# Moving the first half's mixes and receptances of channel mixing into the end of the second recurrence

**Trace summary.** The page is one execution under the profiler, slowest core; times in us unless marked ns, Lnnn a source line. Parts: engine busy times, 40 slices in busy tenths (PEclk is TensorE's granted clock), DMA queues, the critical chain, the costliest instruction groups (busy, mean ns, idle before and its releaser), DMA issues.

```text
span 3250.9 us, 43824 instructions
## 1 busy us (share of the span) xinstructions
PE 3082.3 (95%) x16648; PEld 2570.6 (79%) x16648; DVE 1358.9 (42%) x3056; ACT 1114.3 (34%) x2492; POOL 1008.2 (31%) x938
## 2 busy tenths in 40 slices
PE   6899888899999999999999999999899999998999
PEld 3555556898988888888888989888778877777887
DVE  5784876433333333333333323333411255553134
ACT  2333335333223222332232222233233355554332
POOL 4564553223113122232121221132244233345420
PEclk8898898999999999999999999999999999988999
DMA  6554641343122122122121121121011210111132
GB/s 212 184 181 157 193 147 55 117 139 108 55 73 100 71 77 84 63 78 74 71 90 71 71 85 57 72 102 59 35 59 45 80 39 29 43 36 55 52 113 89
DMA packets 96119, 285.93 MB, mean 88 GB/s; under 512 B 8280, under 2 KB 54872, under 8 KB 87080
## 3 DMA queue, kind: packets, MB, share of 16 engines
q1 hardware_dynamic: 95432, 282.44, 25.3%
q10 hardware_dynamic: 480, 0.69, 0.1%
HBM read 260.94 MB, written 22.15 MB: 87 GB/s over the span
## 4 chain that ended last, share of the span: by engine, by line
PE 77%; POOL 6%; DVE 6%; ACT 5%; issue 4%; DMA 2%; POOLq 0%; SPq 0%; ACTq 0%; DVEq 0%
PE bank L179 22%; PE bank L180 21%; PE bank L181 21%; PE bank L1790 5%; POOL W_lo L219 3%; PE bank L1775 2%; PE bank L2384 2%; DMA W_raw<-in_weights 2%; ACT W_hi L210 1%; PE bank L634 1%; DVE max L1983 1%; ACT prob L1872 1%; POOL y L1214 1%; PE bank L2398 1%; POOL x L1214 1%
## 5 line engine op out<-in xcount | busy, mean ns | idle before, releaser
L2064 POOL TENSOR_SCALAR prob<-prob,inverse 112x376 f32<-112x376 f32 x256 | 144.2, 583 | 1286.3 <-DVE inverse L1989 1286.3
L219 POOL TENSOR_TENSOR W_lo<-W_raw,W_hi 128x1024 fp32r<-128x1024 f32 x138 | 330.1, 2415 | 161.7 <-ACT W_hi L210 158.1
L179 PE MATMUL bank<-ctx_hi,W_hi 128*128 128x376 f32 x1024 | 353.5, 345 | 4.3 <-DVE K_lo L261 2.8
L261 DVE SCALAR_TENSOR_TENSOR K_lo<-bank,vectors,K_hi 128x375 fp32r<-128x375 f32 (+1 forms) x288 | 172.9, 606 | 411.1 <-ACT K_hi L252 411.1
L180 PE MATMUL bank<-ctx_lo,W_hi 128*128 128x376 f32 x1024 | 343.4, 335 | 0.0
L181 PE MATMUL bank<-ctx_hi,W_lo 128*128 128x376 f32 x1024 | 342.8, 335 | 0.0
L179 PE MATMUL bank<-act_hi,W_hi 128*128 128x448 f32 x800 | 319.4, 399 | 9.8 <-DVEq L338 5.6
L180 PE MATMUL bank<-act_lo,W_hi 128*128 128x448 f32 x800 | 299.0, 374 | 0.0
L1936 DVE TENSOR_TENSOR V<-bank,bv 128x512 f32<-128x512 f32 x168 | 116.2, 692 | 437.1 <-PE bank L1790 236.1
L181 PE MATMUL bank<-act_hi,W_lo 128*128 128x448 f32 x800 | 298.6, 373 | 0.0
L1872 ACT ACTIVATE prob<-bank,minus 112x376 f32<-112x376 f32 x256 | 143.7, 574 | 433.4 <-DVE minus L1986 433.4
(11 more groups left out here) (259 smaller groups left out, 6380.6 us busy)
## 6 DMA issues: line engine op xcount, KB each, us to landing
W_raw<-in_weights SPq DMA_DIRECT2D x69, 1024.0 KB, 4.9
ctx_hi<-ctx_split SPq DMA_DIRECT2D x64, 752.0 KB, 4.3
ctx_lo<-ctx_split SPq DMA_DIRECT2D x64, 752.0 KB, 5.8
v_spread<-v_rows SPq DMA_DIRECT2D x128, 224.0 KB
att<-in_ctxT SPq DMA_DIRECT2D x16, 376.0 KB, 5.3
ctx_split<-W_hi SPq DMA_DIRECT2D x16, 376.0 KB, 3.9
ctx_split<-W_lo SPq DMA_DIRECT2D x16, 376.0 KB, 4.9
W_hi<-ctx_split SPq DMA_DIRECT2D x32, 188.0 KB, 4.1
```

Source lines behind the costliest of these rows:

```text
L179: nc.tensor.matmul(dst, left[0], right[0], start=first, stop=False)
L219: pool.tensor_tensor(k.Wl[:, slot, cs, :], k.Wraw[:, cs, :], k.Wh[:, slot, cs, :].bitcast(F32), ALU.subtract).then_inc(*k.w_low.now((n, i)))
L261: dve.scalar_tensor_tensor(out=low, in0=src, scalar=bias, in1=high.bitcast(F32), op0=ALU.add, op1=ALU.subtract).then_inc(*k.banks.draining ...
L2064: pool.tensor_scalar(k.Pm[:, h, :], k.Pm[:, h, :], k.rsum[:, h:h + 1], 1.0, ALU.mult, ALU.mult).then_inc(*k.prob_done.now((n, h)))
```

**Starting point.**

| what | value |
|---|---|
| time, median of 3 | 3248.79 us (3243.31 to 3250.49) |
| the profiled execution's own time | 3252.24 us |
| span of the profiled execution | 3250.9 us |
| PE busy | 3082.3 us (95%), 16648 matmuls |
| DVE busy | 1358.9 us (42%) |
| ACT busy | 1114.3 us (34%) |
| POOL busy | 1008.2 us (31%) |
| granted TensorE clock, mean | 0.968 |
| chain that ended last | PE 77%, POOL 6%, DVE 6%, ACT 5%, issue 4%, DMA 2% |

**Computes.**

```python
att = ((a4 - m) * jax.lax.rsqrt(var + EPS)).reshape(b, l, E) * gn_w + gn_b
x = x + att * g @ Wo.T
xn2 = _ln(x, ln2_w, ln2_b)
sx2 = _token_shift(xn2, state[:, i0])
xk = xn2 + sx2 * ffn_maa_k
xr = xn2 + sx2 * ffn_maa_r
rr = jax.nn.sigmoid(xr @ ffn_Wr.T)
kk = jnp.square(jax.nn.relu(xk @ ffn_Wk.T))
x = x + rr * (kk @ ffn_Wv.T)
return x
```

**Patch.** The first half's mixes for receptance (four chunks, xm r) and for the keys (xm k) and its four receptances move from the start of channel mixing into the tail of the second recurrence, between the tail's own steps on PE, ACT and DVE. The weights fk and fv are split there too, before the stage end. The residual's addition of the second half's output moves behind the stage end. In channel mixing the keys of half 0 come first, the norm's turns of half 1 stand around the values of half 0, the receptances of half 1 come after these values, and the splits of the first cross-attention's k and q are put later on GpSimd, k before q. Banks, weight slots and tiles are assigned anew, with separate tiles for the half-0 data that now outlive the stage end. The number and sizes of the products stay as they were. The core of the diff:

```diff
-         + ["fv", "q1_0", "k1_0", "o1_0"] + [f"{w}1_{g}" for g in range(1, G) for w in ("qko" if g < MADE else "qkvo")] + UNIQUE[UNIQUE.index("q2_0"):])
+         + ["fv", "k1_0", "q1_0", "o1_0"] + [f"{w}1_{g}" for g in range(1, G) for w in ("qko" if g < MADE else "qkvo")] + UNIQUE[UNIQUE.index("q2_0"):])
...
-SLOT = ([0, 1, 0, 2, 1, 0, 1, 1, 0] + [2] * (MADE - 1) + [0, 1, 0, 1]
-        + [2, 3, 0, 1] + [(n + 2) % NSLOT for n in range(len(ORDER) - ORDER.index("q1_1"))])
+SLOT = ([0, 1, 0, 2, 1, 0, 1, 1, 0] + [2] * (MADE - 1) + [0, 1, 0, 2]
+        + [3, 1, 0, 2] + [(n + 3) % NSLOT for n in range(len(ORDER) - ORDER.index("q1_1"))])
...
     k.banks.rotate([("out", half, i) for i in range(HB)], [3, 4, 0, 1] if half else [3, 4, 7])
+    if half:
+        for c in range(C):
+            k.banks.use(("xm", "r", 0, c), (6, 2)[c % 2], True)
+        for b in range(HB):
+            k.banks.use(("rr", b), (5, 2)[b % 2])
+        for c in range(C):
+            k.banks.use(("xm", "k", 0, c), 6, True)
...
     pe_out_chunks(k, 1, 1, range(C - 1))
     pe_out_chunks(k, 1, 2, range(C - 1))
+    pe_out_chunks(k, 1, 3, range(C - 1))
     pe_variance(k, 1, C - 1)
-    pe_out_chunks(k, 1, 3, range(C - 1))
+    pe.wait_ge(*k.outer_done[1, 63])
+    pe_receptance(k, 0)
     pe_spread_root(k, 1, C - 1)
+    pe_receptance(k, 1)
+    pe_receptance(k, 2)
     for i in range(HB):
         pe_out_chunks(k, 1, i, range(C - 1, C))
+    pe_receptance(k, 3)
...
+    for c in range(3):
+        act_xm(k, "r", 0, c)
     act_square(k, 1, C - 1)
+    act_xm(k, "r", 0, 3)
+    act_split_weight(k, W_FFN["fk"])
     act_root(k, 1, C - 1)
+    act_xm(k, "k", 0, 0)
+    act_xm(k, "k", 0, 1)
     act_gated(k, 1, C - 1)
+    act_xm(k, "k", 0, 2)
+    act.wait_ge(*k.outer_done[1, 63])
+    act_receptance(k, 0)
+    act_xm(k, "k", 0, 3)
+    act_receptance(k, 1)
+    act_split_weight(k, W_FFN["fv"])
+    act_receptance(k, 2)
...
-    return k.row if (ln, half) == ("ln1", 0) and i % 2 else k.Z
+    return {("ln1", 0): k.row, ("ln2", 1): k.Z2}.get((ln, half), k.Z) if i % 2 else k.Z
...
+    if n >= 3 * HB:
+        return {0: Z_ORDER[n - 1], 1: None}.get(i, Z_ORDER[n - 2])
...
+    dve_xm(k, "r", 0, 0)
+    dve.wait_ge(*k.scan_done[1, 63])
+    dve_xm(k, "r", 0, 1)
     dve_att(k, 1, C - 1)
+    dve_xm_low(k, "r", 0, 0)
+    dve_xm(k, "r", 0, 2)
     dve_centre(k, 1, C - 1)
+    dve_xm_low(k, "r", 0, 1)
+    dve_xm(k, "r", 0, 3)
+    dve_xm_low(k, "r", 0, 2)
+    dve_xm_low(k, "r", 0, 3)
+    dve_xm(k, "k", 0, 0)
     dve_variance(k, 1, C - 1)
+    dve_xm_low(k, "k", 0, 0)
+    dve_xm(k, "k", 0, 1)
     dve_scale(k, 1, C - 1)
     dve_gated(k, 1, C - 1)
-    dve_rwkv_out(k, 1)
+    dve_xm_low(k, "k", 0, 1)
+    dve_xm(k, "k", 0, 2)
+    dve_xm_low(k, "k", 0, 2)
+    dve_xm(k, "k", 0, 3)
+    dve_xm_low(k, "k", 0, 3)
...
+    pool_split_weight(k, W_FFN["fk"])
     pool_gated(k, 1, C - 1)
+    pool_split_weight(k, W_FFN["fv"])
...
     sp_load_weight(k, W_FFN["fk"])
+    sp_load_weight(k, W_FFN["fv"])
...
+        return (k.Hh[:, c, HALF:NT], k.Hl[:, c, HALF:NT]) if x == "k" else (k.kh[:, c, :], k.kl[:, c, :])
+    return (k.xkh[:, c, :], k.xkl[:, c, :]) if x == "k" else (k.Hh[:, c, 0:HALF], k.Hl[:, c, 0:HALF])
+
+def batch_of(k, x, b, c):
+
+    high, low = xm_to(k, x, b // HB, c)
+    return high[:, columns(b % HB)], low[:, columns(b % HB)]
+
+def receptance(k, b):
+    return k.rr0[:, b, :] if b < 3 else k.rr[:, b - 3, :]
...
 def pe_ffn(k):
-    pe_receptance(k, 0)
-    pe_receptance(k, 1)
-    for i in range(HB):
-        pe_norm_turn(k, "ln2", 1, i)
-    pe_receptance(k, 2)
-    pe_receptance(k, 3)
     for o in range(C):
         pe_ffn_keys(k, 0, o)
-    for b in range(HB, B):
-        pe_receptance(k, b)
-    for b in range(HB):
+    pe_norm_turn(k, "ln2", 1, 0)
+    pe_norm_turn(k, "ln2", 1, 1)
+    pe_ffn_values(k, 0)
+    pe_norm_turn(k, "ln2", 1, 2)
+    pe_norm_turn(k, "ln2", 1, 3)
+    for b in range(1, HB):
         pe_ffn_values(k, b)
         if b >= 2:
             pe_first_turn(k, b - 2)
+    for b in range(HB, B):
+        pe_receptance(k, b)
+        if b < 6:
+            pe_first_turn(k, b - 2)
...
 def act_ffn(k):
-    for c in range(C):
-        act_xm(k, "r", 0, c)
-    act_split_weight(k, W_FFN["fk"])
-    act_receptance(k, 0)
-    act_receptance(k, 1)
-    for c in range(C):
-        act_xm(k, "k", 0, c)
-    for i in range(HB):
-        act_norm_turned(k, "ln2", 1, i, k.xn1)
-    act_shift(k, "ln2", 1, 0, k.xn1)
-    act_receptance(k, 2)
     act_receptance(k, 3)
-    act_split_weight(k, W_FFN["fv"])
-    for c in range(C):
-        act_xm(k, "r", 1, c)
     act_relu(k, 0, 0)
     for c in range(C):
         if c < C - 1:
             act_relu(k, 0, c + 1)
         act_square_high(k, 0, c)
-    act_split_weight(k, W_X[0]["q"])
+    for i in range(HB):
+        act_norm_turned(k, "ln2", 1, i, k.xn)
+    act_shift(k, "ln2", 1, 0, k.xn)
+    act_split_weight(k, W_X[0]["k"])
+    for c in range(C):
+        act_xm(k, "r", 1, c)
+    act_first_turned(k, 0)
+    act_first_turned(k, 1)
     for c in range(C):
         act_xm(k, "k", 1, c)
-    for b in range(HB, B):
-        act_receptance(k, b)
-    act_split_weight(k, W_X[0]["k"])
-    act_first_turned(k, 0)
-    act_first_turned(k, 1)
+    act_receptance(k, 4)
+    act_first_turned(k, 2)
+    act_receptance(k, 5)
+    act_first_turned(k, 3)
+    act_receptance(k, 6)
+    act_receptance(k, 7)
+    act_split_weight(k, W_X[0]["q"])
...
 def dve_ffn(k):
+    dve_rwkv_out(k, 1)
+    for i in range(HB):
+        k.nc.vector.wait_ge(*k.banks.drained(("out", 1, i)))
     dve_moments(k, [k.X[:, HB + i, :] for i in range(HB)], ("ln2", 1))
-    dve_xms(k, "r", 0)
-    for i in range(HB):
+    dve_square(k, 0, 0)
+    dve_square(k, 0, 1)
+    dve_square_low(k, 0, 0)
+    for i in range(2):
         dve_z(k, "ln2", 1, i, z_before("ln2", 1, i))
-    dve_xms(k, "k", 0)
+    dve_square(k, 0, 2)
+    dve_square_low(k, 0, 1)
+    dve_square(k, 0, 3)
+    dve_square_low(k, 0, 2)
+    dve_square_low(k, 0, 3)
+    for i in range(2, HB):
+        dve_z(k, "ln2", 1, i, z_before("ln2", 1, i))
+    dve_ffn_out(k, 0)
+    dve_ffn_out(k, 1)
     dve_xms(k, "r", 1)
+    dve_ffn_out(k, 2)
+    dve_first_turned(k, 0)
+    dve_ffn_out(k, 3)
+    dve_first_turned(k, 1)
+    dve_norm_x(k, "a1", HB - 1)
+    dve_xms(k, "k", 1)
+    dve_first_turned(k, 2)
+    dve_first_turned(k, 3)
     for c in range(C):
-        dve_square(k, 0, c)
+        dve_square(k, 1, c)
         if c:
-            dve_square_low(k, 0, c - 1)
-    dve_square_low(k, 0, C - 1)
-    dve_xms(k, "k", 1)
-    for b in range(HB):
-        dve_ffn_out(k, b)
-        if b >= 3:
-            dve_first_turned(k, b - 3)
-    dve_norm_x(k, "a1", HB - 1)
-    dve_square(k, 1, 0)
-    dve_first_turned(k, 1)
-    dve_square(k, 1, 1)
-    dve_square_low(k, 1, 0)
-    dve_first_turned(k, 2)
-    dve_square(k, 1, 2)
-    dve_square_low(k, 1, 1)
-    dve_first_turned(k, 3)
-    dve_square(k, 1, 3)
-    dve_square_low(k, 1, 2)
-    dve_square_low(k, 1, 3)
+            dve_square_low(k, 1, c - 1)
+    dve_square_low(k, 1, C - 1)
     for b in range(HB, B):
...
 def pool_ffn(k):
     pool = k.nc.gpsimd
     pool_root(k, HB, ("ln2", 1))
-    pool_split_weight(k, W_FFN["fk"])
-    pool_shift(k, "ln2", 1, k.xn1, k.sx1)
-    pool_split_weight(k, W_FFN["fv"])
-    pool_split_weight(k, W_X[0]["q"])
-    pool_split_weight(k, W_X[0]["k"])
+    pool_shift(k, "ln2", 1, k.xn, k.sx)
     pool.wait_ge(k.row_loaded, 16)
     for b in range(B):
         pool_root(k, 1, ("a1", b))
         pool_row(k, "a1", b)
+        if b == 1:
+            pool_split_weight(k, W_X[0]["k"])
         if b == 3:
+            pool_split_weight(k, W_X[0]["q"])
             pool_split_weight(k, W_X[0]["o"])
...
-    for n in (W_FFN["fv"], W_X[0]["q"], W_X[0]["k"], W_X[0]["o"], W_X[1]["q"]):
+    for n in (W_X[0]["k"], W_X[0]["q"], W_X[0]["o"], W_X[1]["q"]):
...
 def ffn_tiles(k, sb):
-    k.xn1, k.sx1 = sb("xn1", [P, C, HB, T + 1]), sb("sx1", [P, C, HB, T])
+
+    k.xkh, k.xkl = sb("x_k_hi", [P, C, HALF], F32R), sb("x_k_lo", [P, C, HALF], F32R)
+    k.rr0 = sb("rr0", [T, 3, D])
     k.xm = sb("xm", [P, 2, HB, T])
-    k.rr = sb("rr", [T, B, D])
-    k.kh, k.kl = sb("k_hi", [P, C, NT], F32R), sb("k_lo", [P, C, NT], F32R)
+    k.rr = sb("rr", [T, B - 3, D])
+    k.kh, k.kl = sb("k_hi", [P, C, HALF], F32R), sb("k_lo", [P, C, HALF], F32R)
     k.f_tmp, k.Z2 = sb("f_tmp", [T, 2, D]), sb("normalised2", [T, D])
 
 def xattn_tiles(k, sb):
```

More of the change, by code:

```diff
@@ L1346, in sp_rwkv @@
     sp_load_weight(k, W_FFN["fk"])
+    sp_load_weight(k, W_FFN["fv"])
 def plan_ffn(k):
     u = k.banks
[L1352 to L1356, removed]
+    u.rotate([("xm", x, 1, c) for x in "rk" for c in range(C)], [0, 1, 2], two=("xm",))
+    lnturn = [("lnturn", "ln2", 1, i) for i in range(HB)]
+    keys = [("fk", 0, o) for o in range(C)] + lnturn[0:2] + [("fv", 0)] + lnturn[2:] + [("fv", 1), ("fv", 2), ("turn", 0, 0), ("fv", 3), ("turn", 0, 1)]
```

(68 more changed lines are left out.)

**After the run.** The edit hardly moved the run time (-0.25%).

The kernel after takes 3239.71 us (median of 10 runs, 3234.55 to 3249.99), the one before 3249.29 us (10 runs, 3243.31 to 3252.73). The ratio is 0.9975, with a 95% interval of 0.9966 to 0.9985: about 8 us less, 5 to 11 by the interval. The profiled execution of the kernel after took 3234.55 us.

The account below looks back on a forecast made before the run. TensorE was taken to set the pace but to wait around the change. Keys 19.5 us earlier minus 4 us longer channel mixing gave about 15.5 us less, 3233 us, with a range of 3220 to 3245.

Parts of the forecast that it names:

- keys 19.5 us earlier: Tail of the second recurrence: filling its waits starts the keys near 497.5 instead of 517.0, about 19.5 us earlier.
- 4 us given back in channel mixing: First half-0 key to half-1 values: takes about 59 us instead of 54.7, so 4 us of gain is lost.
- three receptances fit into waits ahead of the output's last chunk: Tail: three receptances of 2.8 us each go into the 3.3 us chunk wait and the wait for the root.
- the work takes 46 us at full rate: Channel mixing up to half 1's values: the same products plus four norm turns moved in take about 46 us.
- the output's last chunk at 491 and the keys at 497.5: Tail: the output's last chunk starts some 4 us later than before, the keys about 19.5 us earlier.
- About 59 us, 4 us longer: Keys to half 1's values: 46 us of work, 8 us idle and 2.5 us before each half's values.
- 8 us of idle: Channel mixing: estimated TensorE idle because the turns come later and norm and shift are no longer hidden behind keys.
- twice 2.5 us for the squares: Channel mixing: a wait of 2.5 us for the squares before each half's values.
- the norm of half 1 on ScalarE and its shift on GpSimd: Channel mixing: 4.6 us of norm and 3.6 us of shift no longer hidden; the shift precedes the first turns' roots.
- all stays as it was: From the second half's values on: no change in time.
- The strongest way to the other side: Weight splits delay chunk and stage end, mixes hinder the tail, turns' wait doubles: near 3261 us; slower had chance 0.06.

**Why the prediction was right in direction and twice too large.**

The forecast was 3233 us, 15.5 us less than before: keys 19.5 us earlier because mixes and receptances fill the tail's waits, less 4 us given back in channel mixing. The kernel went from 3249.29 to 3239.71 us, at a ratio of 0.9975, so about 8 us less, inside the stated range of 3220 to 3245. The main cause of the gain is the one foreseen, the receptances and mixes in the tail; about half of what they gain (7.1 of 14.1 us) is lost again in channel mixing, at waits behind half 1's norm and a weight split, and through the clock that falls at these waits. What failed is the size of both terms of the sum. In the tail it was the step that three receptances fit into waits ahead of the output's last chunk: the third made a wait of its own, 2.55 us, and the tail gave 14.1 us for 19.5. In channel mixing it was the step that the work takes 46 us at full rate: it kept TensorE busy for 53.0 us, 4.7 of them the price of a slower clock behind new waits, and the stage cost 7.1 us for 4.

**The tail's gain: right mechanism, 14.1 us for 19.5.** From the first placement of step 60 to the first key the tail took 48.8 us before and 34.7 us after. With the four receptances put back behind the stage end it took 42.9 us, and the whole kernel was as slow as before (ratio 0.9993). So the receptances in the waits give 8.2 us; the mixes made in time, together with the weight splits moved there and the addition moved out, give 5.9 us, and without the receptances nothing of the change is left in the end. The forecast put the output's last chunk at 491 and the keys at 497.5; they started at 496.6 and 502.6. The third receptance needs the bank of the first, whose sigmoid stood on ACT behind other copies and a table load of 1.28 us. TensorE waited 2.55 us for it, and matmuls behind it took 0.63 us for 0.39, at the 1.2 GHz level. With this receptance moved behind the output's last chunk the tail took 31.6 us, 3.1 of the 5.4 us that were missing: 1.6 because the wait shrank to 0.97 us, and about 1.5 because the slow matmuls were gone. These 1.5 us are partly luck: of the five runs with the tail of the kernel after, all with the wait of 2.55 us, three had slow matmuls behind it (tails of 34.6 and 34.7 us) and two had none (33.2 and 33.6). The other 2.3 us are accounted for by an estimate: with the third receptance moved, the output's last chunk started 22.6 us after the tail's start, as forecast (491 less 468.2 is 22.8), but the third receptance then runs in no wait, 12 matmuls at 0.23 us or 2.8 us.

**"About 59 us, 4 us longer": 61.8 us, 7.1 longer; the term put too low is the work, mostly for the clock.** The forecast made channel mixing, from the first half-0 key to the first half-1 values, of 46 us of work at full rate, 8 us of idle and twice 2.5 us for the squares. The idle came out smaller, 8.9 us for these 13: three waits for the first turns of 8.4 us in sum, as estimated, and hardly any wait for the squares (0.4 us). The work came out larger. After each of the three waits the granted clock fell, to 0.50 over the 5.9 us behind the third; over the stretch it was 0.89, for 0.97 before. The 230 matmuls were busy 52.95 us; in the run with both causes of the waits cut (the norm chain of half 1 and the split of the attention's k), at a clock of 0.97, they were busy 48.28 us. So 4.7 us are the price of the slower clock. The other 2.3 us over the 46 are work put too low: the kernel before was busy for 47.73 us here at a clock of 0.97, without the norm turns moved in. The forecast had seen the slow clock in the tail and counted its end there, not its return at the new waits.

**What makes the waits: named in part.** The forecast blamed the norm of half 1 on ScalarE and its shift on GpSimd, ahead of the roots. Cutting this chain alone brought 61.8 to 57.0 us. It did not name the split of the attention's k, which the change puts behind the second sequence's root. Cutting the split to 16 of 512 columns alone brought 56.1 us, and both cuts 52.5 us, less than the 54.7 us before. Nor did it name half 1's mixes on VectorE, which stand ahead of the third sequence's residual: with both cuts a wait of 3.82 us stays behind them, and no run moved them. The split does two kinds of harm: the third root waits for it on GpSimd, and VectorE stands still under it. An addition of two SBUF operands took 4.39 us beside the split and 0.69 us without it. So moving the split on GpSimd to a later place, with the first root ahead of the shift, won next to nothing (61.3 us): the first wait shrank from 2.88 to 0.22 us, but the second, behind the chain and the mixes, grew from 2.86 to 5.99, and the split then fell on a mix that took 5.77 us for 0.68, with 3.56 us of TensorE's waiting for a sigmoid behind it in place of the third wait of 2.66. The Trainium skill, "SBUF — State Buffer", section "SBUF: two separate sides", says that a VectorE operation with two SBUF inputs and a GpSimd operation that reads SBUF exclude each other from a shared pair of ports for the whole instruction. These traces agree: in the kernel after, a product with one operand in a PSUM bank took 0.68 us beside the split, and the addition ended at 539.7 us, just after the split at 539.1.

**From half 1's values on "all stays as it was": right.** This stretch took 19.8 us before and 19.4 after. In the six other runs, all edits of the kernel after, it took 19.8 to 21.3 us at a granted clock of 0.86 to 0.90 (0.93 in the kernel after), so it is steady to within some 2 us.

**The strongest way to the other side did not come.** It had the splits of two more weights delay the stage end, and the wait for the turns double. The stage end cost 0.36 us though two more weights are split ahead of it, and the waits for the turns were 8.4 us for the 8 of the sum.

**The profiles' spans mislead here.** They differ by 17.7 us, of which 10.0 us lie after the attention's start, in 14952 matmuls whose number and sizes the change leaves alone, at a granted clock of 0.99 for 0.98. Seen by the span alone, the forecast of 15.5 us would have looked nearly right, and by luck: runs of the kernel after spread from 3234.55 to 3249.99 us, and the profile is of the fastest.

**What to carry to other kernels.**

Work moved into a wait is worth the wait and the slow clock behind it, but the chain that this work used to hide then stands bare: before moving, ask what ran beside it (here a norm, a shift and mixes on three engines) and what will run beside it now. Price each new wait of 2 to 3 us on TensorE with the slow matmuls that follow: here 8.9 us of idle came with 4.7 us of clock. The clock does not fall behind each such wait: behind one of 2.84 us, in the run with the third receptance moved, matmuls took 0.39 us. A weight split on GpSimd is not free while VectorE has operations on two SBUF operands to do, and here moving it only moved whom it blocked.

**What was not expected of the hardware.**

VectorE operations of 0.69 us took 4.39 and 5.77 us beside a GpSimd split of 4.7 us, while one that read a bank kept its 0.68 us. The trace of the kernel before had this to read: two mixes took 5.54 us beside a split. Not all GpSimd work blocks for as long: beside half 1's shift, four instructions of 4.06 us in all, an addition took 1.10 us. And two profiles can differ by 10 us over a stretch of 2650 us with as many instructions on each engine, with the granted clock at 0.98 in one and 0.99 in the other.
